# Embedding of a transformer block: segment rows by a one-hot product instead of a gather, token gathers unrolled

### Which function is being tuned?

```python
# x, segment_label: (8, 1024) integers; token_table: (8000, 192); segm_table: (3, 192), float32
pos = _sinusoidal_pos(seq, 192)
tokens_embed = token_table[input_tensor]
segments_embed = segm_table[segment_label]
h = segments_embed + pos[None, :, :] + tokens_embed
h = h + attention(_layernorm(h, axis=-1), ...)
h = h + experts(_layernorm(h, axis=-1), ...)
```

### What was edited?

The segment indices are loaded as 64 rows of 128, clamped, turned to bf16, written to a scratch row in device memory and read back nine times, once into each of nine partitions. VectorE splits the three segment rows into three bf16 pieces each (nine rows, segw) and compares the nine copies of the index row with 0, 1, 2 (four instructions of 2048 columns); TensorE then multiplies one-hot columns with the nine rows, two tiles to a PSUM buffer (four buffers), one block of tiles ahead of the transposes. GpSimd issues the token gathers alone, 64 of them without a loop and straight from the index tile, without the column copy. VectorE's two additions now take two tiles each; the statistics stay one tile each, and no longer wait for each other. The buffers of a pair are free after the second addition. TensorE's part is unrolled too.

```diff
--- before.py
+++ after.py
@@ -79,6 +79,7 @@
 
 
     qk_heads = nc.dram_tensor("qk_scr", (B, H // 4, 4, HD, 2, N), F16, kind="Internal").ap()
+    seg_scr = nc.dram_tensor("seg_scr", (T,), BF16, kind="Internal").ap()
     qk_scr = qk_heads.rearrange("b j g d k n -> (b j g) d k n")
 
     with top:
@@ -129,26 +130,37 @@
         with ExitStack() as st:
             sb0, ps0, sem0 = alloc(st)
             posb = sb0("posb", [P, TPB, C], F32)
-            ti = sb0("ti", [P, 2, NT], I32)
-            tneg = sb0("tneg", [P, 2, NT], I32)
+            ti = sb0("ti", [P, NT], I32)
+            tneg = sb0("tneg", [P, NT], I32)
+            si = sb0("si", [NT, P], I32)
+            sneg = sb0("sneg", [NT, P], I32)
+            sf = sb0("sf", [NT, P], BF16)
+            SR = 3 * NSEG
+            srow = xqT[0:SR, 0, :].bitcast(BF16)
+            sel = sb0("sel", [SR, 4], F32)
+            segt = sb0("segt", [SR, C], F32)
+            part = sb0("part", [SR, 3, C], F32)
+            cut = sb0("cut", [SR, 3, C], BF16)
+            segw = sb0("segw", [SR, C], BF16)
             EB = 8
-            ixc = sb0("ixc", [P, EB, 2], I32)
+            HB = TPB // 2
             tokb = sb0("tokb", [P, EB, C], F32)
-            segb = sb0("segb", [P, EB, C], F32)
-            e1 = sb0("e1", [P, 2, C], F32)
+            e1 = sb0("e1", [P, 2, 2, C], F32)
             bst = sb0("bst", [P, TPB, 6], F32)
             mv = sb0("mv", [P, TPB, 2], F32)
             std = sb0("std", [P, TPB], F32)
             rstd = sb0("rstd", [P, TPB], F32)
-            epsc = sb0("epsc", [P, 1], F32)
             xn = sb0("xn", [P, 2, C], F32)
             tps = [ps0(f"tps{k}", [CH, 2, 256]) for k in range(2)]
+            gps = [ps0(f"gps{k}", [P, 2, C]) for k in range(4)]
             s_ld = sem0("e_loaded")
             s_const = sem0("e_consts")
             s_idx = sem0("e_indices")
-            s_col = sem0("e_index_column")
-            s_gath = [sem0(f"e_gathered{k}") for k in range(EB)]
-            s_used = sem0("e_gather_used")
+            s_row = sem0("e_segment_row")
+            s_oh = sem0("e_segment_hot")
+            s_gath = [sem0(f"e_gathered{k}") for k in range(EB // 2)]
+            s_seg = sem0("e_segments")
+            s_used = sem0("e_pair_added")
             s_ch = sem0("e_vector_chain")
             s_var = sem0("e_variances")
             s_std = sem0("e_std")
@@ -158,10 +170,18 @@
             with nc.Block() as block:
                 @block.sync
                 def _(sp):
-                    sp.dma_start(ti[:, 0, :], tok_idx).then_inc(s_ld, 16)
-                    sp.dma_start(ti[:, 1, :], seg_idx).then_inc(s_ld, 16)
+                    sp.dma_start(si[:, :], seg_idx).then_inc(s_ld, 16)
+                    sp.dma_start(ti[:, :], tok_idx).then_inc(s_ld, 16)
                     sp.dma_start(posb[:, :, :], pos).then_inc(s_ld, 16)
                     sp.dma_start(bia[:, :], qkv_b).then_inc(s_ld, 16)
+                    sp.dma_start(segt[:, :], seg_table).then_inc(s_ld, 16)
+                    sp.dma_start(sel[:, :], seg_sel).then_inc(s_ld, 16)
+
+                    sp.wait_ge(s_idx, 1)
+                    sp.dma_start(seg_scr.rearrange("(t p) -> t p", p=P), sf[:, :]).then_inc(s_row, 16)
+                    sp.wait_ge(s_row, 16)
+                    for k in range(SR):
+                        sp.dma_start(srow[k:k + 1, :], seg_scr.rearrange("(a n) -> a n", a=1)).then_inc(s_row, 16)
 
                 @block.gpsimd
                 def _(g):
@@ -170,53 +190,66 @@
                     g.wait_ge(s_const, 2)
                     g.affine_select(out=ident[:, :], in_=ident[:, :], compare_op=ALU.not_equal, fill=1.0,
                                     base=0, pattern=[[-1, P]], channel_multiplier=1).then_inc(s_const, 1)
-                    g.wait_ge(s_const, 3)
-                    g.tensor_copy(ident16[:, :], ident[:, :]).then_inc(s_const, 1)
-                    g.tensor_copy(identb[:, :], ident[:, :]).then_inc(s_const, 1)
-                    g.wait_ge(s_idx, 1)
-                    with g.Fori(0, B) as b:
-                        for u in range(TPB):
-                            p = u % EB
-                            step = b * TPB + u
-
-                            g.wait_ge(s_used, step + 1)
-                            g.tensor_copy(ixc[:, p, :], ti[:, :, ds(step, 1)].rearrange("p k a -> p (k a)")
-                                          ).then_inc(s_col, 1)
-                            g.wait_ge(s_col, step + 1)
-                            g.sem_inc(s_seen, 1)
-                            g.indirect_dma_start(
-                                tokb[:, p, :], None, tok_table,
-                                bass.IndirectOffsetOnAxis(ap=ixc[:, p, 0:1].bitcast(U32), axis=0)).then_inc(s_gath[p], 16)
-                            g.indirect_dma_start(
-                                segb[:, p, :], None, seg_table,
-                                bass.IndirectOffsetOnAxis(ap=ixc[:, p, 1:2].bitcast(U32), axis=0)).then_inc(s_gath[p], 16)
+                    for t in range(NT):
+                        p = t % EB
+                        if t == 0:
+                            g.wait_ge(s_idx, 2)
+                        elif t >= EB and t % 2 == 0:
+
+                            g.wait_ge(s_used, (t - EB) // 2 + 1)
+                        g.indirect_dma_start(
+                            tokb[:, p, :], None, tok_table,
+                            bass.IndirectOffsetOnAxis(ap=ti[:, t:t + 1].bitcast(U32), axis=0)).then_inc(s_gath[p // 2], 16)
+                        if t == EB:
+                            g.wait_ge(s_const, 3)
+                            g.tensor_copy(ident16[:, :], ident[:, :]).then_inc(s_const, 1)
+                            g.tensor_copy(identb[:, :], ident[:, :]).then_inc(s_const, 1)
 
                 @block.vector
                 def _(v):
-                    v.memset(epsc[:, :], EPS).then_inc(s_used, EB)
-                    v.wait_ge(s_ld, 64)
+                    v.wait_ge(s_ld, 96)
                     ch = Chain(v, s_ch)
 
-                    for k, rows in enumerate((VOCAB, NSEG)):
-                        ch.link(v.tensor_scalar(tneg[:, k, :], ti[:, k, :], 0.0, float(rows), ALU.is_lt, ALU.mult))
-                        ch.link(v.scalar_tensor_tensor(out=tneg[:, k, :], in0=tneg[:, k, :], scalar=0.0,
-                                                       in1=ti[:, k, :], op0=ALU.add, op1=ALU.add))
-                        ch.link(v.tensor_scalar(ti[:, k, :], tneg[:, k, :], 0.0, float(rows - 1), ALU.max, ALU.min))
-                    v.sem_inc(s_idx, 1)
-                    PER = 4 * TPB + 2
+                    for idx, neg, rows in ((si, sneg, NSEG), (ti, tneg, VOCAB)):
+                        ch.link(v.tensor_scalar(neg[:, :], idx[:, :], 0.0, float(rows), ALU.is_lt, ALU.mult))
+                        ch.link(v.scalar_tensor_tensor(out=neg[:, :], in0=neg[:, :], scalar=0.0,
+                                                       in1=idx[:, :], op0=ALU.add, op1=ALU.add))
+                        ch.link(v.tensor_scalar(idx[:, :], neg[:, :], 0.0, float(rows - 1), ALU.max, ALU.min))
+                        if idx is si:
+                            ch.link(v.tensor_copy(sf[:, :], si[:, :]))
+                        v.sem_inc(s_idx, 1)
+                    ch.link(v.tensor_copy(cut[:, 0, :], segt[:, :]))
+                    ch.link(v.tensor_tensor(part[:, 0, :], segt[:, :], cut[:, 0, :], ALU.subtract))
+                    ch.link(v.tensor_copy(cut[:, 1, :], part[:, 0, :]))
+                    ch.link(v.tensor_tensor(part[:, 1, :], part[:, 0, :], cut[:, 1, :], ALU.subtract))
+                    ch.link(v.tensor_copy(cut[:, 2, :], part[:, 1, :]))
+                    ch.link(v.tensor_scalar(part[:, 2, :], cut[:, 0, :], sel[:, 1:2], None, ALU.mult))
+                    ch.link(v.scalar_tensor_tensor(out=part[:, 2, :], in0=cut[:, 1, :], scalar=sel[:, 2:3], in1=part[:, 2, :],
+                                                   op0=ALU.mult, op1=ALU.add))
+                    ch.link(v.scalar_tensor_tensor(out=segw[:, :], in0=cut[:, 2, :], scalar=sel[:, 3:4], in1=part[:, 2, :],
+                                                   op0=ALU.mult, op1=ALU.add))
+                    v.wait_ge(s_row, 16 + 16 * SR)
+                    for q in range(4):
+                        w = slice(q * T // 4, (q + 1) * T // 4)
+                        v.tensor_scalar(srow[:, w], srow[:, w], sel[:, 0:1], None, ALU.is_equal).then_inc(s_oh, 1)
+                    PER = 2 * HB + 2 * TPB + 2
                     first = ch.n
                     with v.Fori(0, B) as b:
                         ch = Chain(v, s_ch, b * PER + first)
-                        for u in range(TPB):
-                            p = u % EB
-                            step = b * TPB + u
-                            v.wait_ge(s_gath[p], (b * (TPB // EB) + u // EB + 1) * 32)
```

(62 more changed lines are left out.)

### Where does the old version spend its time?

One profiled execution on the slowest core, in us unless ns is written; L12 is line 12 of the kernel. 1 busy time (PEld: TensorE's weight loads), 2 busy tenths in 40 slices (PEclk: granted clock), 3 DMA queues, 4 the chain that ended last, 5 costly groups with the idle time before them and its releaser, 6 DMA issues. The chain is left out here.

```text
span 5683.6 us, 82677 instructions
## 1 busy us (share of the span) xinstructions
PE 4318.2 (76%) x17294; PEld 1532.6 (27%) x17295; DVE 4793.5 (84%) x12246; ACT 3684.7 (65%) x4307; POOL 775.2 (14%) x949
## 2 busy tenths in 40 slices
PE   1157677777768888888888888888888833699999
PEld 0022100000002222222222222222222212686678
DVE  4682799999989999999999999999999977535555
ACT  1136444444449999999999999999999912211111
POOL 6300122222210000000000000000000000250035
PEclk9986555555555555555555555555555555699999
DMA  3202000000003333333333333333333303422233
GB/s 61 39 1 38 11 6 6 6 6 6 6 12 73 72 73 72 72 73 73 72 73 73 73 71 73 73 73 71 73 73 73 72 6 87 131 70 74 77 93 100
DMA packets 914358, 324.83 MB, mean 57 GB/s; under 512 B 828481, under 2 KB 901282, under 8 KB 914018
## 3 DMA queue, kind: packets, MB, share of 16 engines
q1 hardware_dynamic: 892802, 280.13, 23.4%
q0 software_dynamic: 21504, 44.07, 3.1%
HBM read 64.52 MB, written 58.20 MB: 22 GB/s over the span
## 5 line engine op out<-in xcount | busy, mean ns | idle before, releaser
L890 PE MATMUL rem<-lev,ident 128*128 128x512 f16 x1536 | 942.0, 613 | 453.1 <-ACT sq L926 276.4
L993 DVE SCALAR_TENSOR_TENSOR ex<-sq,sc,pw 128x1024 f32<-128x1024 f32 x768 | 988.2, 1287 | 49.3 <-ACT sq L926 49.3
L624 PE MATMUL sps<-kpair,st 16*128 16x512 f16 x1536 | 780.6, 616 | 282.6 <-DVE rx L655 267.7
L891 PE MATMUL rem<-halv,mident 128*128 128x512 f16 x1536 | 971.8, 633 | 0.0
L951 ACT ACTIVATE lnp<-ex,esum 128x1024 f32<-128x1024 f32 x768 | 882.3, 1149 | 0.0
L926 ACT ACTIVATE sq<-rem,sc 128x1024 f32<-128x1024 f32 x768 | 855.7, 1114 | 23.1 <-PE rem L891 4.0
L638 ACT ACTIVATE dab<-sps 128x512 f32<-128x512 f32 x768 | 458.5, 597 | 604.8 <-PE sps L624 604.8
L900 PE MATMUL scp<-st 16*128 16x512 f16 x1536 | 790.2, 616 | 27.0 <-DMA st<-qk_scr 27.0
L933 ACT ACTIVATE rat<-lnp 128x1024 uint16<-128x1024 f32 x768 | 810.3, 1055 | 0.1
L943 ACT ACTIVATE a<-scp,nbst,sc 128x1024 int16<-128x1024 f32 x480 | 576.2, 1200 | 3.4 <-PE scp L900 3.4
L652 DVE CUSTOM_DVE_ANT_0 sums<-sps,dab 128x512 f32<-128x512 f32 x768 | 525.1, 684 | 22.8 <-ACT dab L638 17.2
(11 more groups left out here) (260 smaller groups left out, 5350.6 us busy)
## 6 DMA issues: line engine op xcount, KB each, us to landing
xs_scr<-zero SPq DMA_DIRECT2D x17, 768.0 KB, 6.7
xr<-xs_scr SPq DMA_DIRECT2D x136, 96.0 KB, 1.9
ys_scr<-yo SPq DMA_DIRECT2D x136, 96.0 KB, 1.6
trb<-rmu SPq DMA_TRANSPOSE x768, 3.1
qk_scr<-qk SPq DMA_DIRECT2D x128, 48.0 KB, 1.7
st<-qk_scr SPq DMA_DIRECT2D x96, 64.0 KB, 2.0
st<-qk_scr POOLq DMA_DIRECT2D x96, 64.0 KB, 2.3
x_scr<-xT SPq DMA_DIRECT2D x16, 384.0 KB, 3.5
```

What stands on the lines that cost most here:

```text
L624: ins = pe.matmul(sps[n % 4][:, c, :], stage[u][:, 0, n * P:(n + 1) * P], kpair[u][:, c, :], start=True, stop=True)
L890: pe.matmul(rem[:, cs], ident16[:, :], lev[m % 4][:, cs], start=True, stop=False)
L891: ins = pe.matmul(rem[:, cs], mident[:, :], halv[m % 4][:, cs], start=False, stop=True)
L993: v.scalar_tensor_tensor(out=ex[m % 2][:, :], in0=sq[m % 2][:, :], scalar=s(KAPPA), in1=pw2[m % 2][:, :].bitcast(BF16), op0=ALU.add, op1=A ...
```

### How fast was the old version?

| what | before |
|---|---|
| median of 3 runs | 5685.34 us (5682.57 to 5688.09) |
| the profiled execution | 5685.29 us, span 5683.6 us |
| busy in the span | PE 76%, DVE 84%, ACT 65%, POOL 14% |
| DVE busy, 40 to 80 us and 80 to 120 us | 21.00 and 18.85 us of 40 |
| POOL busy, the same two stretches | 26.19 and 26.49 us of 40 |
| granted TensorE clock, 0 to 320 us | 1.00 of full speed |
| granted clock, 320 to 600 us | 0.94, 0.81, 0.83, 0.91, 0.73, 0.67, then 0.63 to 0.59 |
| granted clock, from 600 us on | 0.50 in the stretches read (to 1200 us) |
| a load issued by SyncE at the start | 0.40 to 0.43 us for each issue, 0.05 us between |
| a store to and a load from the qk scratch | 1.7 and 2.0 us from issue to landing (median) |

### What happened to the run time?

The edit cost 1.2% of the run time.

The change made the kernel slower: 5751.12 us (5747.29 to 5753.84, 4 runs) against 5685.41 us (5682.57 to 5688.09) of the kernel before, a ratio of 1.0115 (95% interval 1.0098 to 1.0133), 66 us. The prediction was 5598 us.

The account below looks back on a forecast made before the run. GpSimd's gathers were taken to pace the embedding, VectorE after the change; with first addition at 21 us plus 122 us for eight blocks plus 2, the next stage starts 88 us earlier, giving 5598 us, 5580 to 5617 in 8 of 10 cases.

Parts of the forecast that it names:

- GpSimd's two gathers for each tile paced the embedding: Embedding before the change: two gathers a tile, 0.98 and 0.95 us busy, set the pace; blocks take 27.4 us each.
- VectorE would be the bound: Embedding after the change: GpSimd needs about 1.3 us a tile, 10.3 us a block, less than VectorE's own work.
- the stage would end 88 us earlier: End of the embedding: the next stage's reduction starts at 21 + 122 + 2 = 145 us instead of 233.5.
- VectorE's first addition: Start of the embedding: moves from 14.3 to about 21 us because the new index preparation comes first.
- the landing of the nine loads: Index preparation ahead of the embedding: the nine loads land some 2 us after their issue.
- the issue of the nine loads (2.9 us) and the four comparisons: Index preparation: nine loads at 0.47 us of issue each, then four comparisons of 0.8 us or more.
- A block: Embedding on VectorE: 9 + 6.3 = 15.3 us for each of eight blocks, 122 us in all, instead of 27.4 each.
- a pair of tiles: Embedding on VectorE: additions and statistics of two tiles take 2.2 to 2.3 us instead of 3.3.
- the segment products stay hidden: Embedding on TensorE: the segment products run a block ahead and stay hidden; no size given.
- TensorE's clock: Behind the embedding: the clock follows TensorE's work, which merely moves earlier; counted as nothing but some microseconds either way.
- what the embedding saves comes off the end: Whole kernel: the embedding ends in a meeting of all engines, so its saving should come off the end.
- The strongest way to the other side: Embedding: unrolled TensorE and GpSimd programs stall on instruction fetches by 12 us a block, giving 5693 us; slower overall had 0.015.

### Why was the prediction wrong?

The prediction said that GpSimd's two gathers for each tile paced the embedding, that without the segment gather VectorE would be the bound, and that the stage would end 88 us earlier. That held. GpSimd is no longer waited for, the gathers of rows cost VectorE no idle time where they had cost 80 us, and the next stage's first reduction started at 139.1 us instead of 233.5, 94 us earlier.

The sizes were close. VectorE's first addition was put at 21 us and came at 22.7. The late part was the landing of the nine loads of the index row: some 2 us were put for it, and the comparisons could start only at 20.1 us, 6.9 us after the last load was issued; the issue of the nine loads (2.9 us) and the four comparisons (2.7 us) were each shorter than put. A block was put at 15.3 us and took 14.3, because a pair of tiles took 1.9 us and not 2.2 to 2.3. So the 94 us against 88 are 8 us of shorter blocks less some 2 us of later start. That the segment products stay hidden held: VectorE waited for none of them.

That TensorE's clock gives or takes only some microseconds held too: the second attention pass began 98.3 us earlier, so between the embedding and it only 4 us more were gained, and in that pass TensorE's granted clock was 0.50 of full speed in both kernels.

The step that failed was that what the embedding saves comes off the end, which takes the rest of the kernel as unchanged because its source is. Its instructions were the same, but they stood elsewhere. The main cause of the measured 66 us is that the change made VectorE's program 20 instructions shorter ahead of the loop of the second attention pass (by a count of the built programs, with the instructions that only wait), and the head of this loop of 249 instructions came to lie 4 instructions ahead of a place (instruction 704) at which instructions have to be fetched. From then on VectorE stood idle twice at the start of each iteration, 2.5 us after the jump back and 2.0 us at that place, 189 us in all over 46 jumps back, and the pass took 165.2 us more (3030.1 against 2864.9). Gain and loss add up: 98.3 us earlier into the pass, 165.2 us more in it, 2 us behind it, together the 69 us by which the profiled spans differ.

That it is the place and nothing of the new embedding was shown in both directions. With eight dummy instructions (memsets of one column) at the start of VectorE's program, in a wait for loads, the changed kernel took 5584.8 us, 101 us less than the old one, and the packets of the queue that brings the instructions fell from 258 to 28. With 237 such instructions in the old kernel, which put its loop 3 instructions ahead of the place 960, the old kernel took 5857.4 us, 173 us more, with 260 packets. With two dummies, which leave the loop across 704, the changed kernel stayed at 5762 us, and the wait at 704 moved up the loop by two instructions.

The strongest way to the other side was named as TensorE's and GpSimd's unrolled programs stalling on their own fetches, at 12 us a block, a price for which no row was given. Fetches were the right family and the engine and the stage were wrong: in the unrolled stage no block was held up, and what stalled was VectorE, in a loop that was rolled before and after, 1,400 us later. The predicted 5598 us is 13 us above what the change gives once the loop lies well, but as a forecast of this kernel it missed, and a chance of 0.97 for faster left too little room for a cost outside the stage.

The Trainium skill, "Runtime: NRT & Kernel Launch", section "Instruction fetch mechanics", says that instructions are held in two blocks of 256, refilled in sequence, and that a taken branch whose target is outside these two blocks must wait for a fetch. The traces agree in part. The places at which the slow loops waited, 704 and 960, lie 256 apart, and both waits come after a jump back; but the pauses in straight code lie 128 apart (ahead of 64 and 192, 0.39 and 0.68 us, in the old kernel with 237 dummies), so for straight code the measured 128 holds, and for loops the spacing is open. By the same section a jump back costs a fetch only when its target has been given up, and the traces agree with it: a loop that crossed 960 by 93 or 171 instructions paid nothing, one that crossed 704 or 960 by 245 or more paid in every iteration. My reading, argued and not shown, is that near the end of the loop the instructions behind it are fetched in place of those that hold its head.

### What carries over to other kernels?

A change in one stage moves every later instruction of the engines that it touches, and a rolled loop of nearly 256 instructions can lose 3.6 us for each jump back (165.2 us over 46) by where its head falls. So price the stage, and then ask of each hot loop how long it is and how far its head stands ahead of such a place (704 and 960 in these programs, counted from 0), counting the instructions that only wait as well. In a profile the sign is idle time put down to "issue" at the first instructions of each iteration, with many more packets on the instruction queue (258 against 28 here); a few dummy instructions in an early wait are the test and, with eight of them here, the cure.

### What did the runs show of the hardware that was not expected?

- Five packets of 8.2 KB were fetched for each jump back (230 more over 46), though the loop itself has only 249 instructions; the queue took 0.1% of the DMA engines' time, so the cost is the 4.5 us for which VectorE waits and not the traffic.
- When both waits fall on one instruction they take 4.66 us (the run with two dummies), when apart 2.54 and 2.01 us. The pass lost 165.2 us of the 189 us for which VectorE stood idle; nearly all of the rest was made up in its waits for ScalarE's square, which fell from 48.7 to 26.2 us over the pass.
- 182 dummies cost nothing that can be seen (5584.4 us against 5584.8 with eight): 61 of them took 1.75 us while VectorE waited for its loads. A pause of 0.40 us ahead of instruction 64 was all that this place cost in a straight run of them.
- The loop of 249 instructions turns from free to slow, with places 256 apart, between 171 and 245 of its instructions behind the place; with places 128 apart, between 28 and 4 instructions ahead of the first. Where exactly was not tried. In straight code VectorE paused at places 128 apart (64 and 192).
